# A graph network in stages: the copy of x in one burst, look-ups and relation gathers spread

### What is the reference?

```python
h = relu(layernorm(x))
x = x + L0(h, src, dst)         # three layers: e = relu((h[dst]-h[src]) @ theta.T + h[src] @ phi.T),
                                # segment_max over src, batch norm over all nodes, relu
h = relu(layernorm(x))
m = clifford_linear(h[src] * relation_emb[edge_type], msg_w, msg_b)
m = m * sigmoid(relation_emb[edge_type] @ gate_w.T + gate_b)
m = m * max(deg_src[src] * deg_dst[dst], 1) ** -0.5
out = x + clifford_linear(h + segment_sum(m, dst), upd_w, upd_b)
```

### What does the change do?

The relation rows are no longer gathered and stored in the counting stage; ScalarE queues the whole copy of x there, 50 pieces at once, and none in the ranking stage. Layer 1 makes 80 look-ups and layer 2 makes 80; the last 40 come in the last stage. The compares that find the first edge of a target in its group, all in layer 1 before, are split over both layers. The last rows get more buffers and another order of steps. In the last stage GpSimd gathers the relation rows itself, two tiles to a chunk, and their products come one chunk to each turn of the first half.

```diff
-COPY = N // CHUNKS
+EARLY = 50
+COPY_EARLY = 1000
...
-        m.relations = dram("relations", (EP, D + 1), F32)
...
-        m.scale = m.gates
+        m.scale = sb("scale", [P, TILES], F32)
...
@@ count_nodes
         @block.gpsimd
-            for t in range(TILES):
-                gather_relation(g, m, t, rel, t % RELS, t // RELS, rel_in, rel_out, gate_kept)
...
         @block.scalar
         def _(a):
-            for t in range(TILES):
-                a.wait_ge(rel_in[t % RELS], (t // RELS + 1) * 16)
-                a.activation(m.gates[:, t:t + 1], rel[:, t % RELS, D:D + 1], ACT.Copy).then_inc(gate_kept, 1)
+            for k in range(EARLY):
+                part = slice(k * COPY_EARLY, (k + 1) * COPY_EARLY)
+                a.dma_start(m.out[part, :], m.x[part, :]).then_inc(m.copied, 16)
 
         @block.sync
         def _(sp):
-            for t in range(TILES):
-                store_relation(sp, m, t, rel, t % RELS, t // RELS, rel_in, rel_out)
-            for q in range(RELS):
-                sp.wait_ge(rel_out[q], len(range(q, TILES, RELS)) * 16)
             sp.wait_ge(table_ready, 1)
...
@@ rank_and_layer0
-            def copy_nodes(c, q, turn):
-                a.dma_start(m.out[bass.ds(c * COPY, COPY), :], m.x[bass.ds(c * COPY, COPY), :]).then_inc(m.copied, 16)
-
-            staged(a, CHUNKS, SLOTS, (1, transposed), (2, root_of_variance), (2, normalise), (2, one_hots), (0, copy_nodes))
+            staged(a, CHUNKS, SLOTS, (1, transposed), (2, root_of_variance), (2, normalise), (2, one_hots))
...
+LOOKED = 80
+DST_EARLY = 60
+
+
+def look_up(g, m, end, t, looked_up):
+
+    to = (m.src_info, m.dst_info)[end]
+    g.indirect_dma_start(out=to[:, t, :], out_offset=None, in_=m.node_table,
+                         in_offset=bass.IndirectOffsetOnAxis(ap=m.gidx[:, end, t:t + 1], axis=0)).then_inc(looked_up, 16)
+
+
+def scales_of(v, m, tiles, degree, chain, degree_ready, root_ready):
...
+    v.wait_ge(root_ready, 1)
+    chain(v.reciprocal(m.scale[:, tiles], degree[:, 1, tiles]))
...
@@ layers
-                for t in range(TILES):
-                    to = (m.src_info, m.dst_info)[n]
-                    g.indirect_dma_start(out=to[:, t, :], out_offset=None, in_=m.node_table,
-                                         in_offset=bass.IndirectOffsetOnAxis(ap=m.gidx[:, n, t:t + 1], axis=0)).then_inc(looked_up, 16)
+                if n == 0:
+                    for t in range(LOOKED):
+                        look_up(g, m, 0, t, looked_up)
+                else:
+                    for t in range(LOOKED, TILES):
+                        look_up(g, m, 0, t, looked_up)
+                    for t in range(DST_EARLY):
+                        look_up(g, m, 1, t, looked_up)
...
-                    for u in (2 * half, 2 * half + 1):
-                        t = c * 2 + u - 2 * half
...
+                    v.scalar_tensor_tensor(junk_k[:, to:to + u * P + P], keys[:, k, 0:u * P + P], m.numbers[:, bass.ds(c + n * CHUNKS, 1), 1],
+                                           first_to[:, GW - P - u * P:GW], ALU.is_equal, ALU.mult,
+                                           accum_out=before[:, bass.ds(c + n * CHUNKS, 1)]).then_inc(compared[n].sem, 1)
...
@@ last_rows
+    XS = 4
-    x2 = sb("x2", [P, 2, 2, D], F32)
+    x2 = sb("x2", [P, XS, 2, D], F32)
-    mv = sb("mv_x", [P, 2, 2, 2], F32)
-    std = sb("std_x", [P, 2], F32)
+    mv = sb("mv_x", [P, 3, 2, 2], F32)
+    std = sb("std_x", [P, 3, 2], F32)
...
-            g.wait_ge(m.copied, CHUNKS * 16)
+            g.wait_ge(m.copied, EARLY * 16)
...
-            steps(CHUNKS, (2, features), (0, normalise), (1, root))
+            steps(CHUNKS, (3, features), (1, root), (0, normalise))
...
-            steps(CHUNKS, (1, turn))
+            steps(CHUNKS, (0, turn))
...
-                if c >= 2:
-                    v.wait_ge(h_ready, c - 1)
+                if c >= XS:
+                    v.wait_ge(h_ready, c - XS + 1)
...
-            steps(CHUNKS, (1, add_row), (0, scales))
...
+            steps(CHUNKS, (2, add_row), (0, scales))
+            scales_of(v, m, slice(0, DST_EARLY), degree, chain, degree_ready, root_ready)
...
 def chunk_step(j):
 
-    return 2 + 5 * j // 3
+    return 3 + 5 * j // 3
+
+
+def mult_step(j):
+
+    return j - 1
...
@@ nodes_and_messages
-            def load_relations(s):
...
+                if j >= LD:
+                    g.wait_ge(hr_ready, j - LD + 1)
+                for u in range(2):
+                    t = 2 * j + u
+                    g.indirect_dma_start(out=rel[:, j % LD, u, :], out_offset=None, in_=m.rel_table,
+                                         in_offset=bass.IndirectOffsetOnAxis(ap=m.gidx[:, 2, t:t + 1], axis=0)).then_inc(rel_in[j % LD], 16)
+                for t in range(DST_EARLY + 2 * j, min(DST_EARLY + 2 * j + 2, TILES)):
+                    look_up(g, m, 1, t, looked_up)
...
-            steps(TURNS, (1, transposed), (1, transposed_messages), (2, normalise), (3, root), (-2, copy_sums))
+            steps(TURNS, (1, transposed), (1, transposed_messages), (2, normalise), (0, late_root), (3, root), (-1, copy_sums))
...
-                    sum_equal(GROUP_AT[s - 1], (1,))
-                if s - 2 in GROUP_AT:
-                    sum_equal(GROUP_AT[s - 2], (2, 3))
+                    sum_equal(GROUP_AT[s - 1], (1, 2, 3))
...
-                v.wait_ge(rel_in[j % LD], (j // LD + 1) * 16)
+                v.wait_ge(rel_in[j % LD], (j // LD + 1) * 32)
+                chain(v.tensor_tensor(m.gates[:, 2 * j:2 * j + 2], m.scale[:, 2 * j:2 * j + 2], rel[:, j % LD, :, D], ALU.mult))
...
-                if s + 3 in CHUNK_AT:
-                    times_relation(CHUNK_AT[s + 3])
+                if s == LATE_AT:
+                    v.wait_ge(looked_up, (TILES - DST_EARLY) * 16)
+                    scales_of(v, m, slice(DST_EARLY, TILES), degree, chain, degree_ready, root_ready)
+                for j in MULT_AT.get(s, ()):
+                    times_relation(j)
```

More of the change, by code:

```diff
@@ L409, in _ @@
             last.then_inc(msg_ps, 1)
[L412 to L426, removed]
 def count_nodes(nc, m):
@@ L440, in count_nodes @@
     table = sb("table", [P, 2, LO, 4], I32)
[L441 to L444, removed]
     hots_used = Signal(sem("hots_used"), DS - 1)
@@ L511, in _ @@
             pe.matmul(ps[:, 4, 1:2], m.ones[:, :], incl[:, 0, LO - 1:LO], start=False, stop=True).then_inc(off_ps, 1)
-        @block.gpsimd
-        def _(g):
-            for t in range(TILES):
-                gather_relation(g, m, t, rel, t % RELS, t // RELS, rel_in, rel_out, gate_kept)
         @block.scalar
         def _(a):
-            for t in range(TILES):
-                a.wait_ge(rel_in[t % RELS], (t // RELS + 1) * 16)
-                a.activation(m.gates[:, t:t + 1], rel[:, t % RELS, D:D + 1], ACT.Copy).then_inc(gate_kept, 1)
+            for k in range(EARLY):
+                part = slice(k * COPY_EARLY, (k + 1) * COPY_EARLY)
+                a.dma_start(m.out[part, :], m.x[part, :]).then_inc(m.copied, 16)
         @block.sync
         def _(sp):
-            for t in range(TILES):
-                store_relation(sp, m, t, rel, t % RELS, t // RELS, rel_in, rel_out)
-            for q in range(RELS):
-                sp.wait_ge(rel_out[q], len(range(q, TILES, RELS)) * 16)
             sp.wait_ge(table_ready, 1)
@@ L922, in _ @@
             chain(v.tensor_copy(m.pidx[:, :], m.meta[:, :, M_POS].bitcast(I32)))
+LOOKED = 80
[5 more added lines that the diff above has]
+def scales_of(v, m, tiles, degree, chain, degree_ready, root_ready):
+    v.tensor_copy(degree[:, 0, tiles], m.src_info[:, tiles, 2])
+    chain(v.tensor_copy(degree[:, 1, tiles], m.dst_info[:, tiles, 1]))
+    chain(v.tensor_tensor(degree[:, 2, tiles], degree[:, 0, tiles], degree[:, 1, tiles], ALU.mult))
+    v.tensor_scalar(degree[:, 0, tiles], degree[:, 2, tiles], 1.0, None, ALU.max).then_inc(degree_ready, 1)
+    v.wait_ge(root_ready, 1)
+    chain(v.reciprocal(m.scale[:, tiles], degree[:, 1, tiles]))
 def layers(nc, m):
@@ L935, in layers @@
     t2 = sb("t2_l", [P, 8, 2], F32)
+    by_layer = range(1, L)
     keys = summed[:, :, :, :].rearrange("p q h e -> p q (h e)")
@@ L939, in layers @@
     before = sb("before_l", [P, TILES], F32)
-    keys_in = [sem(f"keys_in{q}") for q in range(2)]
+    keys_in = [[sem(f"keys_in{l}_{q}") for q in range(2)] for l in by_layer]
     looked_up = sem("looked_up")
-    compared = Signal(sem("compared"), 3)
+    compared = [Signal(sem(f"compared{l}"), 3) for l in by_layer]
     crow = sb("crow", [P, 2, P], F32)
@@ L947, in layers @@
         sem(n) for n in ("coef_ready", "c_ready", "c_ps", "cout_ready", "cout_done", "var_ready", "std_ready"))
-    by_layer = range(1, L)
     xc_ready = [sem(f"xc_ready{l}") for l in by_layer]
@@ L976, in load_keys @@
                     if q % 2 == 0:
[L977 to L984, removed]
+                        ahead_of = (q + 2 * n) % GT
```

(82 more changed lines are left out.)

### What did one profiled run look like?

The page is one execution under the profiler, slowest core; times in us unless marked ns, Lnnn a source line. Parts: engine busy times, 40 slices in busy tenths (PEclk is TensorE's granted clock), DMA queues, the critical chain, the costliest instruction groups (busy, mean ns, idle before and its releaser), DMA issues. The chain is left out here.

```text
span 2332.8 us, 36961 instructions
## 1 busy us (share of the span) xinstructions
PE 1737.3 (74%) x9170; PEld 1437.1 (62%) x9170; DVE 1526.1 (65%) x4869; ACT 1060.5 (45%) x2845; POOL 1242.2 (53%) x1333
## 2 busy tenths in 40 slices
PE   2733777777755568499887965554999999999995
PEld 1312566666643356377775754453888888888884
DVE  3952666666647867477435766666878787787873
ACT  0112344444425672066814645554555555555552
POOL 0775666666636767776777635455775223222112
PEclk9976899988885579799998988877999999999997
DMA  2885667776666436599346856665887667667563
GB/s 63 189 202 145 233 232 239 249 228 228 234 193 117 108 98 185 99 96 93 107 133 81 93 70 186 190 190 183 292 258 198 199 188 201 187 195 204 180 184 107
DMA packets 227498, 399.87 MB, mean 171 GB/s; under 512 B 56509, under 2 KB 166127, under 8 KB 226587
## 3 DMA queue, kind: packets, MB, share of 16 engines
q1 hardware_dynamic: 160186, 219.64, 30.1%
q0 software_dynamic: 65600, 127.71, 28.8%
q10 hardware_dynamic: 1600, 51.20, 6.1%
HBM read 244.31 MB, written 209.83 MB: 195 GB/s over the span
## 5 line engine op out<-in xcount | busy, mean ns | idle before, releaser
L1423 POOL DMA_INDIRECT out<-big,first_dst x100 | 158.1, 1581 | 430.8 <-issue 310.6
L1490 PE MATMUL banks<-upd,wt 128*128 128x256 f32 x1568 | 371.8, 380 | 0.0
L1490 PEld LDWEIGHTS banks<-upd,wt 128*128 128x128 f32 x1568 | 299.1, 191 | 43.7
L1001 POOL DMA_INDIRECT own_rows<-projected,pidx x200 | 189.0, 945 | 81.7 <-issue 41.7
L991 POOL DMA_INDIRECT meta<-node_table,gidx x200 | 194.9, 974 | 70.3 <-issue 60.6
L1578 DVE TENSOR_TENSOR xs<-banks,xs 128x512 f32<-128x512 f32 x196 | 135.0, 689 | 106.4 <-PE banks L1490 105.9
L1023 ACT ACTIVATE big<-summed_l 128x256 f32 (+1 forms) x200 | 81.5, 409 | 267.5 <-DVE summed_l L1119 267.5
L1435 ACT ACTIVATE h_m<-h_m,nmr_m,rstd_m 128x256 f32<-128x256 f32 x392 | 202.4, 593 | 0.4 <-DVE nmr_m L1573 0.4
L1444 ACT ACTIVATE wt<-banks 128x512 f32<-128x512 f32 x196 | 115.5, 594 | 170.2 <-PE banks L1480 169.8
L1111 DVE TENSOR_TENSOR_SCAN maxima_l<-reset,maxima_l,banks 128x256 f32<-128x256 f32 (+1 forms) x200 | 138.4, 734 | 82.2 <-PE banks L1075 81.3
L1066 PE MATMUL banks<-big,wt 128*128 (+1 forms) x800 | 190.9, 381 | 0.0
(11 more groups left out here) (255 smaller groups left out, 4208.2 us busy)
## 6 DMA issues: line engine op xcount, KB each, us to landing
xs<-out SPq DMA_DIRECT2D x98, 512.0 KB, 4.8
out<-xs SPq DMA_DIRECT2D x98, 512.0 KB, 3.1
out<-in_x ACTq DMA_DIRECT2D x50, 1000.0 KB, 5.6
projected<-own_rows SPq DMA_DIRECT2D x100, 256.0 KB, 2.2
relations<-rel_c SPq DMA_DIRECT2D x100, 128.5 KB
rows_f<-sorted_edges SPq DMA_DIRECT2D x50, 256.0 KB, 2.8
xrow<-sorted_edges SPq DMA_DIRECT2D x50, 256.0 KB
projected<-hrow SPq DMA_DIRECT2D x50, 256.0 KB, 2.2
```

The source lines that it names most:

```text
L1001: g.indirect_dma_start(out=rows[:, 2 * q + u, :], out_offset=None, in_=m.projected, in_offset=bass.IndirectOffsetOnAxis(ap=m.pidx[:, 2 * c ...
L1423: g.indirect_dma_start(out=m.out, out_offset=bass.IndirectOffsetOnAxis(ap=m.first_dst[:, t:t + 1], axis=0), in_=rows[:, t, :], in_offset=N ...
L1490: last = pe.matmul(ps[:, 2 + b, n * D:n * D + D], hT[:, c % 2, 2 * b + n, kh * P:kh * P + P], m.upd[:, kh, :], start=False, stop=True, ski ...
```

### How fast was the old version?

| | us |
|---|---|
| time, median of three runs | 2334.62 (2333.31 to 2337.42) |
| the profiled execution's own time | 2334.49 |
| its span | 2332.8 |
| first relation gather, in the counting stage | 57.34 |
| last relation gather begins | 188.09 |
| GpSimd's first instruction in the ranking stage | 202.27 |
| last ranking scatter begins | 691.80 |
| layer 1: first look-up begins | 842.00 |
| layer 1: last gather of projected rows begins | 1107.21 |
| layer 2: first look-up, last gather begin | 1108.46, 1367.23 |
| last rows: first, last scatter begin | 1398.82, 1593.79 |
| last stage: first gather begins | 1606.35 |

### What did the forecast say?

A row of stages with barriers, each paying for its slowest engine: 8 + 25 + 40 + 47 - 5 = 115 us saved, 2334.6 - 115 = 2220 us, range 2165 to 2280.

### Did it help?

The kernel now needs 1.4% less time.

The changed kernel takes 2300.04 us (2296.28 to 2308.96) against 2334.17 us for the kernel before in the same comparison: a ratio of 0.9857, with a 95% interval of 0.9827 to 0.9887. It is faster by 34 us (1.4%), not by the 115 us that were forecast. The span of its profiled execution is 2299.1 us, 33.7 us less than before.

What follows compares the result with a forecast made beforehand.

Steps and rivals of the forecast that it cites:

- 47 us in the last rows: Last rows: GpSimd's 100 scatters idle 128.2 us, mostly for VectorE; deeper buffers should return about 47 us.
- 20 us in layer 2: Layer 2: 20 fewer look-ups before GpSimd's gathers are 25 us, counted as only 20 us.
- layer 1 gave 4 more than counted: Layer 1: 20 fewer look-ups before GpSimd's gathers, 25 us, counted as 20 us.
- TensorE's early finish, 24.2 us: Layers: TensorE had been done only 24.2 us before, copy and store of rows still to follow, limiting the gain.
- 5 us counted: Last stage: 100 relation gathers, 40 look-ups on GpSimd and more VectorE work in the first half lose 5 us.
- TensorE busy above 90%: Last stage: TensorE is at 90% or more there, and its work stays.
- 33 us counted: Counting and ranking: 8 us gained in counting and about 25 us in ranking freed of the copy.
- 25 forecast: Ranking: without the copy, GpSimd's 68.8 us of waiting for VectorE's rows may shrink by about 25 us.
- some 8 us: Counting: relation gathers and stores leave, the whole copy of x enters; 8 us gained.
- in the tail: Counting's end: the copy lasts to about 200 us; the table's store and first ranking gathers sit in its tail.
- The rival: Burst delays store and first gathers, crowded last-stage turns slow by over 1 us: about 2350 us; slower 0.06.

### Why was the prediction wrong on the size, and right on the direction?

**Main cause of the outcome.** By stretches, the 34 us are 30 us from ranking without the copy beside it and 24 us from layer 1, where GpSimd makes 20 look-ups fewer before it gathers, less 20 us that the last stage gives back. Up to the first ranking scatter nothing was won (228.37 against 225.51 us): the burst of the copy ate what the departure of the relation work had freed there. And two terms of the forecast, 47 us in the last rows and 20 us in layer 2, came to 1.2 and 1.8 us. The last rows are the main cause of the gap to the forecast (46 of the 81 us that are missing; layer 2 makes 18, the last stage 15, counting and ranking 6, and layer 1 gave 4 more than counted): their deeper buffers are worth time only if loads and features run ahead as well, and these did not. With both sooner, in that stage alone, the kernel took 2227.67 us, against 2286.29 us for the changed kernel on the same chip; 53.5 of these 58.6 us lie between the stage's first and last scatter.

**Last rows: the step "deeper buffers should return about 47 us" failed.** It was read off GpSimd's 112.7 us of waiting for VectorE, without asking what VectorE itself would wait for. In the kernel before, its additions waited 44.9 us for ScalarE's normalising to free one of two buffers; more buffers took that wait away, and others came in its place. VectorE now adds a row two chunks ahead instead of one, but SyncE issues its load of x rows three chunks ahead, behind a store that waits for the normalising, so the lead of the load over its use fell from two chunks to one. VectorE waited 37.1 us for those loads, and chunks came mostly in pairs of some 2.6 and 5.2 us, instead of an even 3.9 to 4.3 us before: nearly the same mean. With the load one chunk sooner alone, that wait fell to 0.3 us and first to last scatter from 190.2 to 171.6 us; a loop through ScalarE's order, features behind normalising, held the rest. With features sooner as well it fell to 136.7 us. The room was there, and larger than forecast; two leads were missing.

**Layer 2: 20 us counted, 1.8 us measured.** The forecast took TensorE's early finish, 24.2 us, as the room for 20 fewer look-ups. That was too much by some 4 us, and it left out that the change moves half of the compares of keys into this stretch, between VectorE's copies of the projected rows. In the kernel before, the last copy began 19.5 us ahead of the first gather; where that gather waits for the rows it comes 3.7 us behind the last copy, so about 16 us of room were there (an estimate from the two traces). From first to last copy it then took 95.7 us instead of 84.6, and the copies began 23.7 us after the layer's first look-up instead of 20.8: 16 - 11 - 3 leaves 2 us. The rows were stored 21.4 us after GpSimd had finished looking up. With compares of 8 columns the copying took 85.9 us, against 94.0 us with the long ones on the same chip, and the gap fell by 6.6 us. VectorE's waits for keys stayed at 49.7 us there, so they cost little. In layer 1, with as many compares and 44.6 us of waits for their keys, the copies began 8.8 us after the first look-up, and the same cut gave 24.3 us.

**Last stage: 5 us counted, 19.9 us measured.** The forecast saw TensorE busy above 90% and took the GpSimd work as free beside it. But the products of the first turns now stand right behind gathers that GpSimd has only just issued: six for a chunk while look-ups last, about 1.25 us each, or 7.5 us, against turns of 7.35 us before (294.1 us for 40). VectorE waited 15 times, 19.3 us, for relation rows whose gathers took some 6 us in the chain of waits, and TensorE stood behind it. With the products two turns later the stage was 13 us shorter. About 8 us stay open, half of them in the first 36 turns and half in the last 20; between these the turns are nearly as fast as before. The diff begins the messages' products one turn later (`chunk_step`), which may have moved a heavy turn to the end; that is not shown.

**Counting and ranking: 33 us counted, 27 us measured, by other parts.** That ranking without the copy runs faster was right (25 forecast, 30 measured). That counting would end sooner by some 8 us was wrong in its price: the ranking stage began 18.6 us sooner, but its first scatter came 2.9 us later. The forecast had put the table's store "in the tail" of the burst, as if it only queued for a few microseconds. The copy lasted to 221 us instead of 200, and while the table was stored, from 157 to 177 us, its queue held 90.3% of the engines' time; both queues passed 192 packets, the copy's of 64,000 and 4 bytes in turn, the table's nearly all of 4,096 bytes. From 200 to 210 us, with the first gathers under way, three queues passed 94 packets each. The Trainium skill says in DMA: Bandwidth & Descriptors, section Queues, rings and completion order, that a DMA engine goes round the queues that have work and takes one whole packet from each; the trace agrees in its counts, if every packet that the profile lists is one of these. So a store that took 3.1 us before took about 35 us, and the first gathers then kept VectorE waiting 29.3 us. With the copy spread over ranking as before, and all else changed, VectorE's wait for the barrier fell from 37.1 to 5.6 us and the kernel took 2259.73 us, 27 us under the changed kernel's 2286.29: its first scatter came at 176.30 us instead of 227.62, 51 us sooner, for 25 us more from there to the last. The one-burst copy is a loss against that placement, and the gain of these two stages comes from the relation work that left the counting stage.

**The rival** that the forecast named, a burst and crowded turns that eat the gain, did act in both places, at about 26 us and 20 us; together they were too small to turn the sign.

### What carries over to other kernels?

When a stage in a software pipeline is given more buffers, list the lead of every producer, loads and the helper engines' order included, over the consumer after the change; the shortest lead set the pace here, and an alternation of short and long chunks in the timeline was its sign. A large copy "in an idle stage" was not free where that stage ends with a small store: the store and the first loads of the next stage shared the engines packet by packet, so price them at the copy's packets, or spread the copy. And waiting time of one engine for another is room only as far as the other can be made faster: read what that one waits for before counting it.

### What was not expected of the hardware?

- 1 MB in packets of 4,096 bytes beside a copy in packets of 64,000 bytes, each with one of 4 bytes: the two queues passed the same number of packets, 192 each in 20 us, and the small transfer went from 3.1 us to about 35 us.
- TensorE's mean granted clock in the last rows, a mix of full (2.4 GHz) and half (1.2 GHz), was 0.79 in the changed kernel, whose chunks came in pairs with waits between them, and 0.97 with loads and features sooner. In that stage of the changed kernel the same eight products took 1.92 us at one time and 1.05 us at another.
- The same program took 2334.17 us in the first comparison and 2313.50 us in the last, 0.9% apart, and the changed kernel 2300.04 and 2286.29 us, 0.6% apart; differences of single stages are therefore better read within one chip.
